# Attention coefficients as two float16 halves: three float16 products in place of one float32 product

### What does this kernel compute?

```python
h = inlayer2 @ W.T + b                     # (4096, 128)
f1 = h @ w1 + b1
f2 = h @ w2 + b2
logits = f1[:, None] + f2[None, :]         # (4096, 4096)
bias_mat = -1e9 * (1.0 - (adj_mat > 0).astype(float32))
coefs = softmax(leaky_relu(logits, 0.01) + bias_mat, axis=-1)
x = x + coefs @ layernorm(x)
x = x + moe_ffn(layernorm(x))              # top-2 of 8 experts, hidden size 256
```

### What does the change do?

A coefficient word is still written as 32 bits, but `g_row` and `r_col` are now words of two float16 halves, a high one and the rest. The maximum picks one of the two words whole, and a multiplication with the mask byte (0 or 1) takes the place of the minimum. TensorE reads the two halves of `c` in place, four bytes from one value to the next, and forms high x high, high x low and low x high in float16. The rows `Y` are split into a float16 high and low part as well. The splits are made by VectorE for the first parts, and by ScalarE (high) and GpSimd (low) for the others; constants lift the values into the range of float16.

```diff
+C_LIFT = 10.0
+Y_LIFT = 8.25
+BELOW = 1.0 - 2.0 ** -11
+        r_word = sb("r_word", [P, NK])
+        halves_of = lambda w: w.bitcast(F16).rearrange("p (n v) -> p n v", v=2)
+        g_hi, g_lo = (halves_of(g_row[:])[:, :, v] for v in (1, 0))
+        r_hi, r_lo = (halves_of(r_word[:])[:, :, v] for v in (1, 0))
+        c_hi, c_lo = (c[:].bitcast(F16).rearrange("p r (n v) -> p r n v", v=2)[:, :, :, v] for v in (1, 0))
+        y_hi, y_lo = (Y[:].bitcast(F16)[:, :, v * D:v * D + D] for v in range(2))
+        yf = rows[:, :, 0:D]
+        g_raw = [w[:].rearrange("p t d -> p (t d)") for w in (xs, xn2)]
...
 # GpSimd
+            for q in range(1, NK // 4):
+                pool.wait_ge(yh_made, q + 1)
+                pool.tensor_tensor(y_lo[:, 4 * q:4 * q + 4], yf[:, 4 * q:4 * q + 4], y_hi[:, 4 * q:4 * q + 4],
+                                   ALU.subtract).then_inc(yl_made, 1)
+            for b in range(1, NB):
+                pool.wait_ge(ghi_made, b + 1)
+                part = slice(ST * b, ST * b + ST)
+                pool.tensor_tensor(g_lo[:, part], g_raw[b % 2], g_hi[:, part], ALU.subtract).then_inc(glo_made, 1)
             load_adj(3, 1)
...
 # ScalarE
             def g_part(b):
                 act.wait_ge(f1row_ready, b + 1)
-                act.activation(g_row[:, ST * b:ST * b + ST], bank[:, ROWS[b % len(ROWS)], :],
+                if b == 2:
+                    act.wait_ge(glo_first, 1)
+                need(act, glo_made, b - 2)
+                act.activation(g_raw[b % 2], bank[:, ROWS[b % len(ROWS)], :],
                                ACT.Exp, bias=bias_g[:], scale=STEEP).then_inc(grow_ready, 1)
+                act.wait_ge(grow_ready, b + 1)
+                act.activation(g_hi[:, ST * b:ST * b + ST], g_raw[b % 2], ACT.Copy, scale=BELOW).then_inc(ghi_made, 1)
...
-                            act.activation(Y[:, k, 0:D - 1], x_j[:, k, 0:D - 1], ACT.Identity, bias=nmru[:, k:k + 1],
-                                           scale=ru[:, k:k + 1]).then_inc(y_rows, 1)
+                            act.activation(yf[:, k, 0:D - 1], x_j[:, k, 0:D - 1], ACT.Identity, bias=nmru[:, k:k + 1],
+                                           scale=ru[:, k:k + 1]).then_inc(yf_made, 1)
+                            if k % 4 == 3:
+                                act.wait_ge(yf_made, k + 1 - AHEAD)
+                                act.activation(y_hi[:, k - 3:k + 1], yf[:, k - 3:k + 1], ACT.Copy).then_inc(yh_made, 1)
...
 # VectorE
-            for k in range(AHEAD):
-                row_chunk(k)
+            def row_chunk(q):
+                for k in range(4 * q, 4 * q + 4):
+                    ins = dve.tensor_scalar(yf[:, k, 0:D - 1], x_j[:, k, 0:D - 1], mv1[:, k, 0:1], ru[:, k:k + 1],
+                                            ALU.subtract, ALU.mult)
+                link(ins)
+                dve.tensor_copy(y_hi[:, 4 * q:4 * q + 4], yf[:, 4 * q:4 * q + 4]).then_inc(yh_made, 1)
+            row_chunk(0)
+            dve.wait_ge(yh_made, 1)
+            dve.tensor_tensor(y_lo[:, 0:4], yf[:, 0:4], y_hi[:, 0:4], ALU.subtract).then_inc(yl_first, 1)
+            dve.wait_ge(ghi_made, 1)
+            dve.tensor_tensor(g_lo[:, 0:ST], g_raw[0], g_hi[:, 0:ST], ALU.subtract).then_inc(glo_first, 1)
+            row_chunk(1)
...
                     if k == 0:
-                        dve.wait_ge(grow_ready, 1 if first else NB)
+                        dve.wait_ge(glo_first, 1)
+                        need(dve, glo_made, 0 if first else NB - 1)
...
                     dve.scalar_tensor_tensor(
                         c[:, (s * NK + k) % CR].rearrange("p (s i) -> p s i", i=32),
-                        g_row[:, s * ST:s * ST + ST].rearrange("p (s i) -> p s i", i=32), r_col[:, k:k + 1],
-                        at[:, par, :, k // 4, k % 4, :], ALU.max, ALU.min).then_inc(c_ready, 1)
+                        g_row[:, s * ST:s * ST + ST].rearrange("p (s i) -> p s i", i=32), r_word[:, k:k + 1],
+                        at[:, par, :, k // 4, k % 4, :], ALU.max, ALU.mult).then_inc(c_ready, 1)
...
 # TensorE
                 for k in range(NK):
-                    if first:
-                        pe.wait_ge(y_rows, k + 2)
+                    if first and k == 0:
+                        pe.wait_ge(yl_first, 1)
+                    if first and k % 4 == 0:
+                        need(pe, yl_made, k // 4)
                     pe.wait_ge(c_ready, s * NK + k + 1)
-                    mm(bank[:, par, :], Y[:, k], c[:, (s * NK + k) % CR], start=(k == 0), stop=(k == NK - 1)).then_inc(c_used, 1)
+                    hi, lo = (w[:, (s * NK + k) % CR] for w in (c_hi, c_lo))
+                    mm(bank[:, par, :], y_hi[:, k], hi, start=(k == 0), stop=False)
+                    mm(bank[:, par, :], y_hi[:, k], lo, start=False, stop=False)
+                    mm(bank[:, par, :], y_lo[:, k], hi, start=False, stop=(k == NK - 1)).then_inc(c_used, 1)
```

More of the change, by code:

```diff
@@ L276, in gnn_moe_kernel @@
         all_ready = sem("all_ready")
-        y_rows = sem("y_rows")
+        yf_made = sem("yf_made")
+        yh_made = sem("yh_made")
+        yl_first = sem("yl_first")
+        yl_made = sem("yl_made")
+        ghi_made = sem("ghi_made")
+        glo_first = sem("glo_first")
+        glo_made = sem("glo_made")
         w_step = sem("w_step")
@@ L384, in _ @@
             sp.wait_ge(c_used, NK)
-            sp.wait_ge(y_rows, NK + 1)
+            sp.wait_ge(yh_made, NK // 4)
             sp.wait_ge(S_ready, 1)
@@ L449, in _ @@
             pool.tensor_scalar(all_h[:, D:D + 1], ident[:, D - 1:D], float(N), None, ALU.mult)
-            pool.tensor_scalar(steep_e[:], ident[:, D - 1:D], -3e38, None, ALU.mult)
+            pool.tensor_scalar(steep_e[:], ident[:, D - 1:D], -1e25, None, ALU.mult)
             pool.tensor_copy(back[:, D:D + 1], ident[:, D - 1:D]).then_inc(pool_step, 1)
@@ L703, in supertile @@
                         act.activation(b2hl[0:1], b2_raw, ACT.Copy, scale=W_SCALE).then_inc(b2_hi, 1)
-            act.wait_ge(y_rows, AHEAD + 1)
+            act.wait_ge(yh_made, AHEAD // 4)
             supertile(0, first=True)
@@ L826, in _ @@
             link(tt(tmp[:, 4:5], tmp[:, 3:4], tmp[:, 2:3], ALU.max))
-            link(dve.tensor_scalar(tmp[:, 5:6], tmp[:, 4:5], STEEP, None, ALU.mult))
+            link(dve.tensor_scalar(tmp[:, 5:6], tmp[:, 4:5], STEEP, -C_LIFT, ALU.mult, ALU.add))
             dve.scalar_tensor_tensor(bias_g[:], tmp[:, 1:2], STEEP, tmp[:, 5:6], ALU.mult, ALU.subtract)
             dve.scalar_tensor_tensor(bias_r[:], F2, STEEP, tmp[:, 5:6], ALU.mult, ALU.subtract)
-            dve.tensor_scalar(bias_u[:], F2, -1.0, None, ALU.mult).then_inc(bias_ready, 1)
+            dve.tensor_scalar(bias_u[:], F2, -1.0, Y_LIFT, ALU.mult, ALU.add).then_inc(bias_ready, 1)
             turn(0, 2, 0)
             dve.wait_ge(ru_exp, 2)
-            dve.tensor_copy(Y[:, :, D - 1], u_col[:]).then_inc(y_rows, 1)
+            dve.tensor_copy(yf[:, :, D - 1], u_col[:])
+            dve.tensor_scalar(r_hi, r_col[:], BELOW, None, ALU.mult)
             link(dve.tensor_tensor(ru[:], rs1[:], u_col[:], ALU.mult))
             dve.scalar_tensor_tensor(nmru[:], mv1[:, :, 0], -1.0, ru[:], ALU.mult, ALU.mult)
-            def row_chunk(k):
-                dve.tensor_scalar(Y[:, k, 0:D - 1], x_j[:, k, 0:D - 1], mv1[:, k, 0:1], ru[:, k:k + 1],
-                                  ALU.subtract, ALU.mult).then_inc(y_rows, 1)
-            for k in range(AHEAD):
-                row_chunk(k)
+            dve.tensor_tensor(r_lo, r_col[:], r_hi, ALU.subtract)
+            def row_chunk(q):
[10 more added lines that the diff above has]
+            row_chunk(1)
             turn(0, 3, 0)
```

### What did one profiled run look like?

How to read it: one execution, slowest core, us unless ns; L and a number is a source line. 1 busy time by engine, 2 the same in 40 slices (tenths; PEclk the granted TensorE clock), 3 DMA queues, 4 the chain that set the end, 5 groups by cost and what they waited for, 6 DMA issues and landing times.

```text
span 451.8 us, 6802 instructions
## 1 busy us (share of the span) xinstructions
PE 405.8 (90%) x2190; PEld 223.3 (49%) x2190; DVE 361.5 (80%) x855; ACT 183.2 (41%) x318; POOL 182.3 (40%) x226
## 2 busy tenths in 40 slices
PE   2799899999997999999999999997869799989981
PEld 2693343534532544544344445444557566665651
DVE  0345978989999999999999999975747677775784
ACT  0709961112520121123122041338667766657750
POOL 8930600201000402002007777177004677778791
PEclk9999999999999999999999999998969999999996
DMA  5999999999990999999921111011501333327154
GB/s 183 212 106 105 105 106 114 216 164 185 99 91 0 88 131 218 135 131 103 106 20 43 48 42 44 11 50 49 151 0 37 91 91 91 103 88 225 47 168 130
DMA packets 48597, 46.64 MB, mean 103 GB/s; under 512 B 4802, under 2 KB 44498, under 8 KB 48307
## 3 DMA queue, kind: packets, MB, share of 16 engines
q0 software_dynamic: 21440, 26.19, 46.9%
q1 hardware_dynamic: 26370, 19.99, 16.5%
q10 hardware_dynamic: 752, 0.02, 0.1%
HBM read 82.92 MB, written 13.59 MB: 214 GB/s over the span
## 4 chain that ended last, share of the span: by engine, by line
PE 43%; DVE 34%; DMA 9%; ACT 8%; issue 3%; POOL 1%; SPq 0%; ACTq 0%; DVEq 0%
DVE c L1063 20%; PE bank L1334 18%; DVE maskT L789 5%; DMA x<-in_x 4%; PE bank L1227 3%; DMA share<-in_L_gnn_inlayer 3%; PE bank L1380 2%; ACT maskT L669 2%; PE bank L1412 2%; PE bank L1431 1%; ACT share L598 1%; PE bank L1394 1%; PE bank L1396 1%; PE bank L1395 1%; PE bank L1433 1%
## 5 line engine op out<-in xcount | busy, mean ns | idle before, releaser
L1334 PE MATMUL bank<-c,Y 128*128 128x512 f32 x512 | 230.8, 599 | 6.8 <-DVE c L1063 6.1
L1063 DVE SCALAR_TENSOR_TENSOR c<-g_row,r_col,maskT 128x512 f32<-128x512 f32 x256 | 178.6, 739 | 6.6 <-PE bank L1334 5.0
L1334 PEld LDWEIGHTS bank<-c,Y 128*128 128x128 f32 x512 | 93.7, 190 | 125.7 <-issue 83.9
L531 POOL DMA_INDIRECT choice_y<-Y,mask x62 | 68.1, 1099 | 46.7 <-DVE Y L1134 29.0
L516 POOL DMA_INDIRECT sorted_x<-rows,share x48 | 52.8, 1100 | 52.9 <-DVE share L1023 39.0
L464 POOL DMA_DIRECT2D mask<-in_adj x24 | 15.6, 658 | 135.1 <-DVE maskT L789 135.1
L789 DVE STREAM_TRANSPOSE maskT<-mask 128x1024 uint32<-128x1024 uint32 x32 | 39.4, 1234 | 0.0
L1140 DVE SCALAR_TENSOR_TENSOR maskT<-mask,maskT 128x1024 f16<-128x1024 f32 x16 | 20.3, 1270 | 22.4 <-ACT maskT L669 22.4
L726 ACT ACTIVATE g_row<-bank,b1T 128x256 f32<-128x256 f32 x62 | 26.0, 470 | 6.6 <-PE bank L1396 6.6
L1123 DVE TENSOR_SCALAR g_row<-g_row 128x512 f16<-128x512 f32 x31 | 13.5, 436 | 18.5 <-ACT g_row L726 14.4
L719 ACT ACTIVATE mask<-bank 128x512 f16<-128x512 f16 x31 | 18.5, 598 | 18.3 <-PE bank L1380 17.7
(11 more groups left out here) (209 smaller groups left out, 631.1 us busy)
## 6 DMA issues: line engine op xcount, KB each, us to landing
mask<-in_adj POOLq DMA_DIRECT2D x24, 512.0 KB, 18.8
mask<-in_adj POOLq DMA_DIRECT2D x32, 128.0 KB, 25.8
mask<-sorted_x SPq DMA_DIRECT2D x31, 132.0 KB, 2.2
sorted_x<-share SPq DMA_DIRECT2D x2, 1584.0 KB, 35.0
maskT<-choice_y SPq DMA_DIRECT2D x10, 256.0 KB, 4.6
share<-in_L_gnn_inlayer SPq DMA_DIRECT2D x2, 1024.0 KB, 9.8
share<-in_x POOLq DMA_DIRECT2D x8, 256.0 KB, 11.9
out<-x SPq DMA_DIRECT2D x8, 256.0 KB, 2.7
```

The costliest lines, as they stand in the source:

```text
L531: pool.indirect_dma_start(out=choice_y, out_offset=bass.IndirectOffsetOnAxis(ap=xt_id[:, t % XR, i, D:D + 1].bitcast(U32), axis=0), in_=y_ ...
L1063: dve.scalar_tensor_tensor(c[:, (s * NK + k) % CR].rearrange("p (s i) -> p s i", i=32), g_row[:, s * ST:s * ST + ST].rearrange("p (s i) -> ...
L1334: mm(bank[:, par, :], Y[:, k], c[:, (s * NK + k) % CR], start=(k == 0), stop=(k == NK - 1)).then_inc(c_used, 1)
```

### How fast was the old version?

| | before |
|---|---|
| median of 3 runs | 453.17 us |
| profiled execution, span | 451.8 us |
| TensorE busy | 405.8 us (90%) |
| VectorE busy | 361.5 us (80%) |
| ScalarE busy | 183.2 us (41%) |
| GpSimd busy | 182.3 us (40%) |
| chain that ended last | TensorE 43%, VectorE 34%, DMA 9%, ScalarE 8% |

### What happened to the run time?

New time over old: 1.011, so slower.

The changed kernel took 457.91 us, the median of 4 runs (456.38 to 458.87), against 453.21 us before. The ratio is 1.011, with a 95% interval of 1.0077 to 1.0143: the change made the kernel slower by 1.1%. The forecast was 444.5 us.

The account below looks back on a forecast made before the run. The prediction took VectorE and TensorE as both full in the attention stage, with only VectorE's idle time to win: 5.7 + 2.0 + 0.7 + 3.7 - 2.5 - 1 = 8.6 us off 453.21 us, so 444.5 us, range 439 to 451 us.

Parts of the forecast that it names:

- a price of 1 us: First supertile: ScalarE's further copies and GpSimd's differences should just end before the second supertile starts, costing perhaps 1 us.
- the 5.7 us booked: First supertile: VectorE's idle time of 5.7 us, counted as time that can be won.
- 2.0 us were booked: After the first supertile, up to 105 us: VectorE's idle time of 2.0 us, counted as won.
- 4.4 us were booked: From the third supertile on: VectorE's idle time, summed as 0.7 and 3.7 us, counted as won.
- the forecast 0.65 us: TensorE, attention stage: three float16 products at 0.21 to 0.22 us each, 0.65 us a tile instead of 0.86 us.
- The rival: TensorE reads halves at half rate: 1.28 us a tile, bounding all supertiles, about 545 us; chance of slower overall 0.08.
- a lower clock: Thinner TensorE stream: a lower clock would do part of the half-rate loss; no size; chance of slower overall 0.08.
- the later windows: VectorE idle under 1 us from 105 to 219 us (0.7 in the sum) and 3.7 us in the last three windows.
- late only at the end of this stage: First supertile: GpSimd's differences, 1.3 to 2.2 us each, should just end before the second supertile starts.
- its 20 us as covered: Load of x: starts earlier, when the last row product is done, so its 20 us should be covered.
- 2.5 us were forecast: Before the first tile: VectorE's first splits and the wait for ScalarE's rounding add about 2.5 us.

### Why was the prediction wrong?

**The main cause: GpSimd's subtractions stopped VectorE.** The forecast was 444.5 us and the kernel took 457.91 us. The forecast took VectorE's coefficients (the instructions that make the 128 x 512 tiles TensorE multiplies) as unchanged, 256 of them at about 0.74 us, and GpSimd's 14 new subtractions, which make the low float16 halves, as work beside them that only had to be done in time, at a price of 1 us. That step failed, and it is why the change lost time at all. The coefficient instruction reads two tensors from SBUF, `g_row` and the mask, and in these traces it hardly gets on while GpSimd reads SBUF. The 32 coefficients of the first supertile took 34.84 us in sum instead of 23.83 us, one of them 4.03 us, and that supertile took 39.4 us instead of 32.5 us. Three variants bear this out from different sides. With GpSimd's subtractions replaced by fills that only write, the sum was 23.88 us and the kernel took 451.88 us, 0.45% less than the kernel before, measured beside it at 454.19 us. With nothing but 14 such subtractions added to the kernel before, into a scratch tile, it took 462.82 us, 2.2% more than the 453.7 us beside it, and one coefficient stood still for 14.05 us. With the subtractions made by VectorE itself and nothing left out, no coefficient took over 0.78 us and the kernel took 453.18 us, level with the same 453.7 us; of its profiled gain of 4.9 us over the changed kernel, 2.7 us lie ahead of the second supertile and 2.2 us behind the seventh, where the cause is open. The Trainium skill, page "SBUF — State Buffer", section "Who interferes with whom", says that a VectorE instruction with two SBUF inputs contends with a GpSimd instruction that reads SBUF, and not with one that only writes. By that rule, the runs agree: coefficients met by fills stayed at 0.78 us or less, those met by copies with one input, in a variant with copies in place of the subtractions, took up to 1.19 us, and those met by single subtractions with two inputs 1.6 to 1.8 us.

This cause is about 6 us (457.91 against 451.88 us with fills) of the 13.4 us by which the forecast was off. Even without it the forecast of 444.5 us would have been missed by 7.4 us, through gains that did not come: with fills the first supertile gave 1.3 us of the 5.7 us booked, the second lost 1.7 us where 2.0 us were booked, the five behind it gave 0.4 us and the rest 1.5 us, where 4.4 us were booked from the third supertile on. The next paragraphs take these up.

**TensorE's own time came out close to the forecast, and won next to nothing.** The three float16 products start 0.226 us apart where the clock is full, 0.68 us for a tile against the forecast 0.65 us and the 0.86 us before. The rival, that halves four bytes apart are read at half rate (1.28 us for a tile), is refuted by the same number. The other part of it, a lower clock, did come, with a mean granted clock of 0.87 in the first supertile, but VectorE waited for TensorE only once there, for 2.2 us against 5.0 us before, so the clock does not explain the longer time. But the forecast turned the idle time of VectorE in the later windows (0.7 + 3.7 us) into a gain. Only 1.8 us of these 4.4 us ended with a matmul, and those were matmuls of the expert routing, not the product that the change makes shorter. Of all the idle time before coefficients only 5.0 us had ended with a matmul, all of it in the first supertile, and the row that shows this was among those that the forecast quoted. From the third to the seventh supertile the kernel went from 157.6 to 157.4 us. That the chain of before ran through TensorE's matmuls there says little: the two engines were busy for 153.0 us (TensorE) and 155.8 us (VectorE) of those 157.6 us. A variant with a fourth product, 0.90 us for a tile, was bound by TensorE and took 161.8 us for the same five supertiles. The last supertile and the expert layer together were 1.5 us shorter after the change, by a cause that is open.

**The first supertile had less to give than its idle time.** The forecast booked all 5.7 us. Even without the contention (with fills in place of the subtractions) the supertile took 31.2 us instead of 32.5 us, and VectorE still waited 4.6 us for TensorE. The four float32 row sums between tiles 4 and 8 are still there, and TensorE now waits for the low halves of Y, the 128 x 128 tiles that it multiplies the coefficients with: in the kernel after, tile 4 waited 2.0 us for GpSimd, which was busy with its constants until 56.0 us and made the low half from then on. The forecast expected GpSimd to be late only at the end of this stage; it was late at its start.

**The load of x was not covered.** The forecast let x, which the second supertile needs, arrive earlier, as its load starts earlier, and took its 20 us as covered. With fills in place of the subtractions the load was issued 0.6 us earlier than before and landed at 94.3 us against 94.0 us; VectorE waited 3.2 us for it where it had waited 1.7 us before, and the second supertile took 34.4 us instead of 32.7 us. In the kernel after, VectorE came so late that it did not wait, and its second supertile took 30.8 us: this hid 1.9 us of the 6.9 us lost in the first. The work ahead of the first coefficient cost 1.3 us in the profiled pair, where 2.5 us were forecast; this start differs by up to 2.8 us between variants in which nothing ahead of it was changed (48.5 us with fills and three products, 51.3 us with four), so the size of this term stays open.

### What carries over to other kernels?

Before moving elementwise work to an idle GpSimd, look at what VectorE runs at that moment: if its instruction reads two tensors from SBUF and GpSimd's reads any, the work is not beside VectorE's but in its way, and 14 subtractions cost more there (11 us of coefficient time) than on VectorE itself (9.9 us). When two engines are level, unloading one of them wins only the waits of the other that a row names as ended by it, not its idle time as a whole. And a wait won just ahead of a transfer that lands at its own time is given back there.

### What was not expected of the hardware?

- VectorE's wait did not end with one GpSimd instruction. It lasted through a run of twelve subtractions that followed each other without a gap, 14.05 us for an instruction of 0.75 us. In the changed kernel, after a run of five, GpSimd waited 0.54 us for ScalarE, and from then on coefficients got in between at 1.6 to 1.8 us each, and most of GpSimd's subtractions took 1.5 to 1.8 us instead of about 1.15 us. This went on in subtractions with no idle time recorded between them (from 67.14 us), each of which began within 0.15 us of the end of the ScalarE copy that it reads. Whether inputs that come only just in time are what lets VectorE in is not shown.
- TensorE reads a float16 moving operand of 512 columns whose values lie four bytes apart in 0.226 us from start to start at full clock.
- In the changed kernel the granted clock of TensorE fell in places to 1.2 GHz, the lower of its two levels: the first supertile had a mean of 0.87 with TensorE busy for 32.79 of 39.40 us, against 1.00 before with 31.56 of 32.50 us. A product's start-to-start time in such a stretch was 0.43 us. In the third to seventh supertile the mean was 0.98, and they took 157.4 us against 157.6 us before, so it cost nothing that can be seen there.
